# Two layers of attention: context operands built inside the main order, and causal zeros written by a GpSimd select

## What was changed

It has two parts. First, the three stages become one block: the projections, the router and K0 and V0T of all elements, with loads on two queues. The rest (A1, C1, VW1 of the four elements, in the order 1, 2, 3, 0) become operations of the main order (KA, KC, KM, KL, VB, VW, and the stores CA, CC, CW), in tiles that the layers use later; the first output transposes (ATT) and the initialisation INI wait for their end. The keys of layer 1 are kept without zeros between heads, so a product has 77 columns and 64 rows where it had 154 and 128. Wf1 and Wf2 are loaded after that, and the memset of three rows of KS moves into the main order. Second, S no longer adds the mask to the diagonal blocks by a product of `mask` and `identb`; GpSimd puts zeros over them in the exponentials (SEL), and VAL waits for that. MAX keeps its mask product. The estimate of GpSimd's NM goes from 1.8 to 1.3 us, and the constants that place the groups are set anew.

```diff
-RING = {n: r for r, names in (("any", "ATT LT1 LT2 LT3 XT4 PT0 PT1 SAO CAQ PV0 CO0 CO1 FF1 FF2 QKV MAX MT OT SC0 SC1"),
+RING = {n: r for r, names in (("any", "ATT LT1 LT2 LT3 XT4 PT0 PT1 SAO CAQ PV0 CO0 CO1 FF1 FF2 QKV MAX MT OT SC0 SC1 KA KC VW"),
                               ("st", "S")) for n in names.split()}
+SPANS = [(c, f) for c in range(NCH) for f in range(F1) if f * 2 * M < (c + 1) * P and (f + 1) * 2 * M > c * P]
+BUILT = (1, 2, 3, 0)
...
-            op("pool", "NM" + k, b, t, i, 1.8, ("dve", "NM" + k, b, t, i))
+            op("pool", "NM" + k, b, t, i, 1.3, ("dve", "NM" + k, b, t, i))
...
+    op("pool", "ONE", 0, 0, 0, 8.0)
+    op("sp", "KEEP", 0, 0, 0, 1.6, ("pool", "ONE", 0, 0, 0), lat=3.0)
+    op("pool", "VZ", 0, 0, 0, 2.5)
+    for n, b in enumerate(BUILT):
+        last = BUILT[n - 1] if n else -1
+        for i in range(2 * BANKS):
+            op("pe", "KA", b, 0, i, 0.75)
+            op("act", "KA", b, 0, i, 0.47, ("pe", "KA", b, 0, i), ("sp", "CA", last, 0, i // BANKS))
+        for c in range(BANKS):
+            op("pe", "KC", b, 0, c, 0.75)
+            op("act", "KC", b, 0, c, 0.47, ("pe", "KC", b, 0, c), ("sp", "CC", last, 0, 0))
+            op("dve", "KC", b, 0, c, 0.45, ("act", "KC", b, 0, c), ("pool", "KL", b, 0, c - 2) if c >= 2 else ("pool", "KL", last, 0, c + 2))
+            op("pool", "KM", b, 0, c, 0.5, ("dve", "KC", b, 0, c))
+            op("pool", "KL", b, 0, c, 0.6, ("pool", "KM", b, 0, c))
+        for c in range(NCH):
+            mine = [x for x, (cc, f) in enumerate(SPANS) if cc == c]
+            op("pool", "VB", b, 0, c, 0.4, ("pool", "VZ", 0, 0, 0), ("pe", "VW", last, 0, c))
+            op("dve", "VB", b, 0, c, 0.25, ("pool", "VZ", 0, 0, 0), ("pe", "VW", last, 0, c))
+            op("pe", "VW", b, 0, c, (len(mine) + (c == NCH - 1)) * D * F, ("pool", "VB", b, 0, c), ("dve", "VB", b, 0, c))
+            op("dve" if c % 2 else "act", "VW", b, 0, c, 0.42, ("pe", "VW", b, 0, c), ("sp", "CW", last, 0, 0))
+        op("sp", "CC", b, 0, 0, 1.0, *each("pool", "KL", b, 0, BANKS), lat=2.2)
+        if b:
+            for kk in range(2):
+                op("sp", "CA", b, 0, kk, 0.4, *[("act", "KA", b, 0, kk * BANKS + c) for c in range(BANKS)], lat=4.0)
+            op("sp", "CW", b, 0, 0, 0.4, *[("dve" if c % 2 else "act", "VW", b, 0, c) for c in range(NCH)], lat=6.0)
+    ended = [(e, n, b, 0, i) for b in BUILT for e, n, k in (("pe", "KA", 2 * BANKS), ("pe", "KC", BANKS), ("pe", "VW", NCH), ("pool", "KL", BANKS)) for i in range(k)]
+    ended += [("sp", "CC", b, 0, 0) for b in BUILT] + each("act", "KA", 0, 0, 2 * BANKS) + [("dve" if c % 2 else "act", "VW", 0, 0, c) for c in range(NCH)]
+    op("pool", "INI", 0, 0, 0, 4.0, *ended)
...
                 op("pe", "VAL", b, w, s, (HALF if len(units) == 4 else 2 * P) * F + 0.22,
-                   *[("act", "S", b, w, 4 * s + u) for u in range(len(units))], ("act", "QKV", b, hf, 7))
+                   *[("act", "S", b, w, 4 * s + u) for u in range(len(units))], ("act", "QKV", b, hf, 7), ("pool", "SEL", b, w, s))
+                if units[0][0][4]:
+                    blocks = sum(len(pieces) for pieces in units)
+                    op("pool", "SEL", b, w, s, 0.2 + 0.15 * blocks, *[("act", "S", b, w, 4 * s + u) for u in range(len(units))])
             op("act", "EVO", b, w, 0, 0.55, ("pe", "VAL", b, w, len(SLOTS[hf]) - 1), ("pe", "OT", *before, 0), ("dve", "NLN1", b, 7, 0))
...
-            turn("ATT", b, t, 0.35, [tile("pe", "SAO", b, t - 1)], *[("dve", "OT", b, NG * hf + g, 0) for g in range(NG)])
+            turn("ATT", b, t, 0.35, [tile("pe", "SAO", b, t - 1)] if b or t else [("pool", "INI", 0, 0, 0)], *[("dve", "OT", b, NG * hf + g, 0) for g in range(NG)])
...
+        PE_PLAN = [*range(0, 10), "R0", *range(10, 14), "R1", "T0", "R2", "T1", "R3", *range(14, 20), "T2", "T3"]
...
+                sp.dma_start(ctxT[:], a["ctxT"]).then_inc(ctx_in, 16)
+                for n in ("wk0", "wv0"):
+                    sp.dma_start(w[n][:], a[n]).then_inc(w_in[n], 16)
+                for n in bias:
+                    sp.dma_start(bias[n][:], a[n]).then_inc(bias_in, 16)
+                for n in ("wk1", "wv1"):
+                    sp.dma_start(w[n][:], a[n]).then_inc(w_in[n], 16)
...
+                    sp.wait_ge(k0_built, b + 1)
+                    sp.dma_start(scr["K0"][b, :, :], K0s[b % 2][:].rearrange("p f h m -> p (f h m)")).then_inc(k0_stored[b % 2], 16)
+                    if b == 1:
+                        sp.wait_ge(r_masked, 1)
+                        sp.dma_start(scr["mask"].rearrange("b m n -> m b n"), mask_bf).then_inc(r_mask, 16)
+                    sp.wait_ge(t_out, NCH * (b + 1))
+                    sp.dma_start(scr["V0T"][b, :, :], V0Ts[b % 2][:].rearrange("p c n -> p (c n)")).then_inc(v0_stored[b % 2], 16)
                 sp.wait_ge(r_mask, 32)
+                sp.wait_ge(later_in, 16 * (len(later) - 1))
+                for u in range(2):
...
+                act.dma_start(cur[:], a["x"][0].rearrange("(t p) d -> p t d", p=P)).then_inc(x_in, 16)
+                act.dma_start(expo[:], a["half"].partition_broadcast(P)).then_inc(x_in, 16)
+                for tile, n in router_in:
+                    act.dma_start(tile if n == "rw2" else tile[:], a[n]).then_inc(r_in, 16)
+                act.dma_start(wqkv[:], a["wqkv"]).then_inc(qkv_in, 16)
+                act.dma_start(rw1, a["rw1"]).then_inc(r_in, 16)
...
+                def blocks(b):
+
+                    if b == 0:
+                        dve.wait_ge(v_out, KD)
+                        dve.wait_ge(k_out, KD)
+                        dve.wait_ge(heads_made, 7)
+                    if b >= 2:
+                        dve.wait_ge(t_mm, NCH * (b - 1))
+                    for f, dst in enumerate((V0A[b % 2][:, 0:8 * M], V0B[b % 2][:, 8 * M - 4 * P:16 * M - 4 * P])):
+                        dve.scalar_tensor_tensor(dst.rearrange("p (h m) -> p h m", h=8), kv0[:, 1, f, b, :].unsqueeze(1).broadcast_to([P, 8, M]), 4.0,
+                                                 heads, ALU.mult, ALU.mult).then_inc(v0_built, 1)
+                    if b >= 2:
+                        dve.wait_ge(k0_stored[b % 2], 16)
+                    for f in range(KD):
+                        last = dve.tensor_tensor(K0s[b % 2][:, f, :, :], kv0[:, 0, f, b, :].unsqueeze(1).broadcast_to([P, 8, M]), heads, ALU.mult)
+                    last.then_inc(k0_built, 1)
+
...
+                    elif item[0] == "T":
+                        b = int(item[1])
+                        pe.wait_ge(r_made, 5)
+                        pe.wait_ge(v0_built, 2 * (b + 1))
+                        for c in range(NCH):
+                            bank_free(pe, (item, c))
+                            o = bank[slot[item, c] % RING_A]
+                            if c <= 4:
+                                last = pe.transpose(o[:, 0:P], V0A[b % 2][:, c * P:(c + 1) * P], ident[:])
+                            if c >= 4:
+                                last = pe.transpose(o[:, P:2 * P], V0B[b % 2][:, (c - 4) * P:(c - 3) * P], ident[:])
...
+            def v1_pieces(eng, half, b, c, signal):
+
+                q = slice(half * DK, (half + 1) * DK)
+                for x, f, r, c0, c1, m0 in pieces:
+                    if spans[x][0] == c and r == half:
+                        last = eng.tensor_copy(V1[x][q, c0:c1], v1[f // (F1 // 2)][q, f % (F1 // 2), b, m0:m0 + c1 - c0])
+                last.then_inc(signal, 1)
...
+                    if name == "ONE":
+                        pool.memset(KS[KEEP_ROW:MAX_ROW + 2, :, :, :].bitcast(F32), ONE_PAIR).then_inc(ones_made, 1)
+                        until(pool, 1, ones_made)
...
+                        v1_pieces(pool, 0, b, i, signal)
+                    elif name == "KM":
+                        after(pool, "dve", "KC", b, 0, i)
+                        if built_before[b] is not None:
+                            until(pool, C_WAIT[built_before[b]], stored_C)
+                        pool.tensor_copy(four_heads(cpart[1], i), four_in_bank(crow[i % 2])).then_inc(signal, 1)
+                    elif name == "KL":
+                        after(pool, "pool", "KM", b, 0, i)
+                        pool.tensor_tensor(four_heads(cpart[2], i), four_in_bank(crow[i % 2]), four_heads(cpart[1], i), ALU.subtract).then_inc(signal, 1)
+                    elif name == "INI":
+                        context_built(pool)
+                        pool.memset(mask_rows[:], 1.0).then_inc(step_made, 1)
+                        pool.memset(mask_cols[:], 0.0).then_inc(step_made, 1)
+                        for x in range(2):
+                            pool.memset(prob[x][:, HM + 1:], 0.0).then_inc(step_made, 1)
+                            pool.memset(prob[x][:, HM:HM + 1], 1.0).then_inc(step_made, 1)
+                        small_steps += 6
+                        pool.wait_ge(step_made, small_steps)
```

(137 more changed lines are left out.)

561 lines of the change are left out of this document (233 added, 328 removed).

## The program it belongs to

```python
def _block_sparse_self_attn(x):                      # B, S, D = 4, 1024, 256; 16 heads of 16
    q, k, v = split(x @ qkv_w.T)
    scores = einsum('bhqd,bhkd->bhqk', q, k) / sqrt(256)
    block_repr = k.reshape(B, nb, 64, D).mean(axis=2)
    r = relu(block_repr @ r_w1.T + r_b1) @ r_w2.T + r_b2
    keep0 = sigmoid(r[0, :, 0]) > 0.5                # batch 0 decides for all
    scores = where(allowed_pos(keep0), scores, NEG)
    scores = where(triu(ones((S, S), bool), k=1), -inf, scores)
    return (softmax(scores) @ v) @ sa_out_w.T + sa_out_b

# layer 0, memory = ctx_1024 (4, 77, 256)
tgt = tgt + _block_sparse_self_attn(layernorm(tgt, n1_g, n1_b))
tgt = tgt + _mha_cross(layernorm(tgt, n2_g, n2_b), memory)      # 16 heads of 16
tgt = tgt + relu(layernorm(tgt, n3_g, n3_b) @ ff_w1.T + ff_b1) @ ff_w2.T + ff_b2
# layer 1, 16 heads of 64, K = V = ctx_1024
q, k, v = Q @ Wq + bq, K @ Wk + bk, V @ Wv + bv
attn = softmax(where(attn_mask, -1e9, q @ k.T / sqrt(64)))
return layernorm((attn @ v) @ Wo + bo + Q) * ln_g + ln_b
```

## Baseline

| | before |
|---|---|
| time, median of 3 | 1663.53 us (1659.64 to 1666.79) |
| profiled execution, time | 1665.91 us |
| its span | 1664.2 us |
| PE busy | 1577.6 us (95%) |
| PEld busy | 1097.3 us (66%) |
| DVE busy | 939.4 us (56%) |
| ACT busy | 942.7 us (57%) |
| POOL busy | 392.6 us (24%) |
| mean granted TensorE clock | 0.974 |

### Profiler output for the unedited kernel

The page is one execution under the profiler, slowest core; times in us unless marked ns, Lnnn a source line. Parts: engine busy times, 40 slices in busy tenths (PEclk is TensorE's granted clock), DMA queues, the critical chain, the costliest instruction groups (busy, mean ns, idle before and its releaser), DMA issues. The chain is left out here.

```text
span 1664.2 us, 27021 instructions
## 1 busy us (share of the span) xinstructions
PE 1577.6 (95%) x9754; PEld 1097.3 (66%) x9754; DVE 939.4 (56%) x1974; ACT 942.7 (57%) x2632; POOL 392.6 (24%) x565
## 2 busy tenths in 40 slices
PE   7784899999999999999999999999999999999996
PEld 5563454567776656677676656677775667687874
DVE  4454688525676675436765666255758763345332
ACT  3451366865656565766556565756555666646442
POOL 2004000214222121324121212252222112243322
PEclk9895899999999999999999999999999999999998
DMA  6434600001400010202300000123200100020000
GB/s 201 190 161 166 178 14 2 2 3 54 122 12 18 5 37 1 86 14 77 95 5 18 21 17 4 38 71 87 76 5 17 34 5 4 10 80 4 4 7 10
DMA packets 52081, 81.28 MB, mean 49 GB/s; under 512 B 8579, under 2 KB 45560, under 8 KB 49136
## 3 DMA queue, kind: packets, MB, share of 16 engines
q1 hardware_dynamic: 51952, 79.60, 15.0%
HBM read 33.53 MB, written 20.55 MB: 32 GB/s over the span
## 5 line engine op out<-in xcount | busy, mean ns | idle before, releaser
L1213 ACT ACTIVATE U<-bank 128x512 f32<-128x512 f32 x576 | 324.2, 604 | 116.9 <-PE bank L1069 63.1
L1336 DVE TENSOR_REDUCE mxp<-bank 128x1 f32<-128x512 f32 (+3 forms) x608 | 359.1, 654 | 52.0 <-PE bank L1050 30.0
L1251 ACT ACTIVATE prob<-bank,neg 128x77 f32<-128x77 f32 x1024 | 244.3, 349 | 84.0 <-DVE neg L1364 83.3
L1004 POOL TENSOR_TENSOR prob<-prob,rec 128x616 f32<-128x616 f32 x128 | 156.5, 1224 | 541.5 <-DVE rec L1374 541.1
L1364 DVE TENSOR_REDUCE neg<-bank 128x4 f32<-128x308 f32 x256 | 119.3, 472 | 192.1 <-PE bank L1022 188.9
L1066 PE MATMUL bank<-QS,KS 99*128 99x512 bf16 (+3 forms) x768 | 217.0, 330 | 3.8 <-ACT U L1213 2.6
L1048 PE MATMUL bank<-KS,QS 97*128 97x512 bf16 (+3 forms) x768 | 204.8, 330 | 5.7 <-DVE mxp L1336 4.2
L1301 DVE TENSOR_TENSOR cur<-bank,cur 128x256 f32<-128x256 f32 x128 | 53.9, 421 | 216.9 <-PE bank L1022 216.7
L1081 PE MATMUL bank<-U,V 128*17 128x512 f32 (+3 forms) x1536 | 154.6, 491 | 0.0
L1259 ACT COPY probT<-bank 128x512 f32<-128x512 f32 (+1 forms) x192 | 92.6, 526 | 108.7 <-PE bank L1128 107.3
L1022 PE MATMUL bank<-A,x4T 128*128 128x308 f32 x512 | 153.5, 427 | 0.0
(11 more groups left out here) (165 smaller groups left out, 2399.8 us busy)
## 6 DMA issues: line engine op xcount, KB each, us to landing
QS<-U SPq DMA_DIRECT2D x96, 128.0 KB, 2.4
KS<-U SPq DMA_DIRECT2D x96, 128.0 KB, 2.4
scr_VW<-c_VW SPq DMA_DIRECT2D x4, 1280.0 KB
VW<-scr_VW SPq DMA_DIRECT2D x4, 1280.0 KB, 5.5
scr_A<-c_A SPq DMA_DIRECT2D x4, 1232.0 KB
A<-scr_A SPq DMA_DIRECT2D x4, 1232.0 KB
out_y<-cur SPq DMA_DIRECT2D x32, 128.0 KB, 1.7
U<-in_x SPq DMA_DIRECT2D x24, 128.0 KB, 2.0
```

What stands on the lines that cost most here:

```text
L1004: pool.tensor_tensor(x, x, rec16[:, k, i * half:(i + 1) * half].unsqueeze(2).broadcast_to([P, half, M]), ALU.mult).then_inc(signal, 1)
L1213: act.activation(probs[:, k % 2, i % 4, :], have(act, name, b, t, i)[:], ACT.Exp).then_inc(signal, 1)
L1251: last = act.activation(prob[k][:, h * M:(h + 1) * M], o[:, r * M:(r + 1) * M], ACT.Exp, bias=neg16[:, k, h:h + 1])
L1336: dve.reduce_max(mxp[:, t % 2, part, hd:hd + per, y], o[:, 0:per * w].rearrange("p (h n) -> p h n", h=per), AX.X).then_inc(signal, 1)
```

## Expected

TensorE was taken as the bound from 250 us on, after a setup in three stages. 1664 - 28 (start) - 28 (mask products) + 6 (waits) = 1614 us, range 1586 to 1642.

## Measured

Run time went down by 2.9%.

The changed kernel takes 1613.03 us (median of 4 runs, 1608.51 to 1619.86), the kernel before 1662.68 us beside it. The ratio is 0.9709, with a 95% interval of 0.9671 to 0.9747: about 50 us less. The profiled execution took 1612.19 us.

A forecast was written before the change was run, and what follows sets the result against it.

The forecast's parts named there:

- the merged start: Setup before the layers: one block instead of three stages gives 96 us, takes 68 us of moved work, gaining 28 us.
- the mask products taken from TensorE: Causal zeros in S: 512 products of 128 columns at about 54 ns leave TensorE, 28 us, nearly all on the path.
- new waits: Layers, from exponential to value product: selects lengthen the way on three slots per group; 6 us allowed.
- The first block: Start of the kernel: first 33 us, transposes, router's chain and stores; ends near 60 us instead of 156.
- The moved products: Context operands of four elements moved into the main order: about 65 us, put at 68 for the narrower 77-column products.
- filled gaps and new chains would cancel: Early layers: context products fill TensorE gaps; their short chains and single A and VW buffers eat about as much again.
- The way to the other side: Layers: slow or queued selects stall TensorE 0.5 us on 96 slots (48 us), context chains add 10: 1676 us; slower 0.05.
- 0.6 us was estimated: GpSimd select in the layers: four 128x128 blocks at a time take 0.6 us, some 85 us in all.

## Afterwards

### Why the prediction was right, and what the runs say of each term

The forecast was 1614 us (1586 to 1642): 28 us less for the merged start, 28 us less for the mask products taken from TensorE, 6 us more for new waits. Measured were 1613.0 us.

**The main cause is the start of the layers.** Before, three stages with a barrier after each ran until 156 us, with TensorE busy for 107.4 us of it; now one block runs until 58 us with 39.8 us of TensorE time, and 66.6 us of context products stand in the main order. With this part alone and the mask product kept, the kernel took 1628.5 us against 1660.9 us: 32.3 of about 50 us. What it removes is time in which TensorE had nothing to do: 48.6 us before the layers began, and now 18.2. The largest of these waits of the kernel before (us, times, longest) were the router's block, where TensorE stood for 14.0 us from the end of the context products to its first product and later for 4.7 us, the turn of the loop over pairs of elements with 8.9 us, and the products of the values that waited for ScalarE:

```profile
PE bank L844 <- DVE attn L812: 18.7, 2, 14.0
PE c_ps L564 <- PEq L421: 10.5, 2, 8.9
...
PE c_ps L580 <- ACT c_V L637: 6.0, 3, 2.1
```

The moved work costs TensorE about the same in its new place: 39.8 + 66.6 = 106.4 us, where the three stages had 107.4 us. Two things can be mixed in this, and no run parts them: the products became narrower, and the granted clock in the old stages was low (0.80 from 33 to 156 us). The mean granted clock of the kernel rose from 0.974 to 0.983. Much of the low clock lay where TensorE had little to do: from 123 to 156 us, in the router's stage, it was granted 0.51 and was busy for 10.6 of 33 us.

```profile
123.00:156.00 33.00, 10.57 (x46) 10.19 (x46) 18.92 (x36) 3.62 (x1) 13.46 (x19) 0.51 0.41 154
```

**The first block, forecast to end near 60 us, ends at 58**, so the layers begin 98 us earlier, where 96 were forecast. The projections end not at 33 us as assumed but at 48, with the router's products and the transposes between them; the last 6 us are stores and the start of the next block, with TensorE idle.

**The moved products, forecast at 68 us, cost 66.6 us** (TensorE busy in the layers 1470.2 us before, 1536.8 us with this part alone). The profile gives the narrow products of the kernel after 22.8 + 9.0 us; the rest is the products of the values with Wo (VW) and their bias row.

**That filled gaps and new chains would cancel was right too**, as far as the traces tell: TensorE's idle time in the layers is 38.0 us before and 37.5 us with the first part alone. The forecast for the part, a gain of 28 us, was 4 us too small, because both of its terms were off to the same side: 98 us earlier and 66.6 us moved in, where it had 96 and 68.

**The mask products, forecast at 28 us, cost 26.3 us.** Two kernels with the same order and one-column selects, one with the 512 products and one without, took 1634.3 and 1608.0 us: 51 ns a product with its weight load. By TensorE's busy time it is 29.1 us between these two, 27.0 between the first part alone and the changed kernel, and 23.6 in the kernel before: 46 to 57 ns. The estimate came from the difference of the 512 and the 128-column product in the trace, 54 ns. The mean of 221 ns that the trace gives for one product would have said 113 us; the records of neighbouring products overlap, as the 96.0 us of busy time for all 512 show, and even these are far above what their removal gave. The Trainium skill, "TensorE: Matmul & The Clock Gate", section "Wait — 56ns, not 53.3ns?", gives 55.6 ns from start to start for 128 columns at full clock; that lies within what the runs here show.

**The 6 us for new waits held in the changed kernel, and not where the select stood alone.** With the first part alone TensorE is idle for 37.5 us from the start of the layers to the end, in the changed kernel for 42.6: 5.1 us more. The steady stretch says the same: of 1350 us it leaves 17.1 idle with the first part alone and 22.8 after. The stretch for the first part alone, for one-column selects, and for one-column selects with the mask product put back:

```profile
210.00:1560.00 1350.00, 1332.92 (x8468) 933.48 (x8467) 767.92 (x1649) 809.42 (x2279) 353.56 (x510) 1.00 0.11 34
```

```profile
210.00:1560.00 1350.00, 1329.44 (x8108) 921.01 (x8108) 765.89 (x1653) 810.17 (x2303) 383.02 (x656) 1.00 0.11 34
```

```profile
210.00:1560.00 1350.00, 1333.50 (x8486) 929.72 (x8483) 766.72 (x1648) 808.12 (x2282) 376.30 (x649) 1.00 0.11 34
```

From these traces, one execution each, the 5 us come from two things:

- About 2 us is the length of the selects. With selects of one column in the same order the idle time of the layers is 40.6 instead of 42.6 us, and that of the steady stretch 20.6 instead of 22.8. The medians, 1608.0 and 1613.0 us, are 5.0 us apart; multiplied by the granted clock of each execution they are 1.4 us apart.
- 2.5 to 4 us come with the relief of TensorE itself. From the kernel with one-column selects and the mask product to the one without the product nothing else changes, neither the selects nor the order, and the idle time rises from 38.1 to 40.6 us in the layers and from 16.5 to 20.6 in the steady stretch: with less to do, TensorE waits more for engines whose work stayed the same.

The order made for the select costs nothing that the traces show: with one-column selects and the product, TensorE is idle for 38.1 us, and for 37.5 without any select and in its own order. The medians, 1634.3 and 1628.5 us, shrink from 5.8 us apart to 1.3 when multiplied by the clock.

The times seem to say something else. From 1628.5 us with the first part alone to 1613.0 us the select keeps 15.5 us by the medians, so of 26.3 us 11 would have come back. But the four executions of each lie 9 and 11 us apart, those of the first part alone in step with the granted clock (1625.4 us at 0.988, 1634.0 at 0.983), and the difference is good to about 7 us only. The profiled pair differs by 21.9 us, and times multiplied by the granted clock by 20.5. The forecast had 22. So the runs put the select's share between 15 and 22 us and do not show its term wrong.

The waits of TensorE in the kernel after (us, times, longest):

```profile
PE bank L1174 <- POOL prob L1033: 8.4, 6, 2.5
...
PE bank L1127 <- POOL U L1007: 4.1, 8, 1.0
PE bank L1094 <- DVE mxp L1411: 4.1, 10, 1.1
```

The value product L1127 waits 4.1 us for the select L1007, in eight pieces of up to 1.0 us out of 96 slots. With one-column selects this wait is gone, and half of it comes back at other places. The largest wait, for the normalisation L1033, is also in the kernel before with 6.6 us.

With the three old stages in place the select gave 7.9 us (1660.9 to 1652.9; 10.9 when the times are multiplied by the clock), clearly less than 22; there the allowance of 6 us would have failed. The waits of that kernel:

```profile
PE bank L1061 <- DVE mxp L1349: 5.5, 12, 1.3
PE bank L1035 <- ACT U L1181: 5.1, 3, 2.9
PE bank L1094 <- POOL U L991: 4.3, 10, 1.0
PE bank L1030 <- PEq L733: 3.9, 1, 3.9
PE bank L1079 <- ACT U L1226: 3.8, 11, 1.0
```

TensorE has 23.6 us less to do (1446.6 instead of 1470.2 us) and 10.6 us more idle time. Only 4.3 us of it stands beside the select; the rest is spread over short waits for VectorE's maxima and ScalarE's exponentials, that is, for engines whose work did not shrink. I read this as the same effect as above, TensorE with less to do in a fixed order catching up with them; for this kernel no run took one of these waits away, so here it is argued and not shown.

One explanation of mine was refuted. I held that the new placement constants were what lets the select pay. The changed kernel with the old constants took 1610.5 us, no slower than with the new, and the select alone with the new constants took 1658.1 us, 5 us more than with the old. Why the select adds 5 us of idle time beside the other part and 10.6 us without it stays open. The two orders of the select alone differ by 5 us through such constants only, so part of it may be no more than the luck of an order.

**That the sum came out within 1 us is luck.** The first part gave 4 us more than forecast and the select 0 to 7 us less, and the four executions of the changed kernel alone lie between 1608.5 and 1619.9 us. The way to the other side, selects that stall TensorE by 0.5 us on each of 96 slots, did not come: the selects took 634 ns for four blocks, where 0.6 us was estimated, and 407 ns for two, and stalled it for 4.1 us in all.

### What to carry to other kernels

When a kernel bound by TensorE begins with stages of little overlap, the gain of merging them is the idle time of that engine before its steady stretch, and the work moved can be counted at its full price: here 98 us earlier less 66.6 us of work. Price a small product that is taken away by the slope between sizes and not by its mean duration. Then expect a part of what one engine is relieved of to come back as short waits for the others, even where the engine that took the work over is fast: here 2.5 to 4 us of 29 with nothing changed but the products, and 10.6 of 24 us where the select stood alone, while the wait that names the new instruction showed only 4. And before a difference of 5 us between medians of four executions is given a cause, set idle and busy time of the profiled executions and the granted clocks beside it: two such differences here, 5.0 and 5.8 us, shrank to 1.4 and 1.3 us when each time was multiplied by its granted clock.

### What the runs showed of the hardware that I had not expected

A long write by GpSimd held up VectorE. In the router's stage of the kernel before (start, length, idle before and its releaser), the eight normalisations L812 needed 11.45 us. The last line gives the durations of the eight in ns, least, median and longest:

```profile
134.71 11.45 DVE L812 TENSOR_SCALAR attn<-cur,prob 128x256 f32<-128x256 f32 x8 [1.64 <-POOL prob L776]
...
139.06 6.95 POOL L795 MEMSET KS<- 3x8192 f32 x1
...
146.21 1.01 PE L844 MATMUL bank<-x2T,attn 128*128 128x2 f32 x4 [4.69 <-DVE attn L812]
```

```profile
L812 DVE TENSOR_SCALAR attn<-cur,prob x8: 400/589/7092, 134.7 to 139.1; 128x256 f32<-128x256 f32 x8
```

The last of them started at 139.1 us, beside GpSimd's memset of KS, took 7.09 us and ended with the memset; TensorE waited 4.7 us for it. In the kernel after the memset has moved behind the block, and the same eight take 2.66 us:

```profile
17.46 2.66 DVE L707 TENSOR_SCALAR attn<-cur,U 128x256 f32<-128x256 f32 x8
```

```profile
L707 DVE TENSOR_SCALAR attn<-cur,U x8: 401/402/404, 17.5 to 19.7; 128x256 f32<-128x256 f32 x8
```

The Trainium skill, "SBUF — State Buffer", section "SBUF: two separate sides", describes a pair of ports that GpSimd shares with VectorE instructions in a mode that uses two ports, as an exclusive lock held for a whole instruction. Both traces agree with that; they do not show the mode of these normalisations, and no run here moved the memset alone.

GpSimd's select is cheap for its size: 634 ns for 512 elements of a partition and 407 ns for 256, so 0.89 ns an element. The Trainium skill, "GPSIMD Engine Reference", section "3.1 Elementwise — side-by-side cycle accounting", gives two rates, 769 ns for 512 elements in a tight loop and 1.03 cycles an element where the ports are the limit. At the 1.2 GHz that the section uses, the second is 0.86 ns an element, an estimate from the page's figures; the select's 0.89 ns is near it, and its 634 ns lie below the 769.
